# A pairwise-product kernel whose DMAs deal the rows of a tile over the DMA engines in turn

## The chip, the cores and the metric

The kernel runs on one core of a Trainium2 chip. A core has TensorE (PE), VectorE (DVE), ScalarE (ACT), GpSimd (POOL) and SyncE (SP), which work side by side and signal one another through semaphores, a scratch memory (SBUF) of 128 partitions, accumulation memory (PSUM) behind TensorE, and 16 DMA engines that move data between DRAM and SBUF. A DMA that SyncE or ScalarE issues is cut up over these engines. The metric is device time in microseconds from the start to the end of one execution. Before the change three runs gave 504.24, 504.46 and 504.70 us, a median of 504.46 us.

## The reference

For each of 512 samples there are 40 feature vectors of length 128. Each is projected with a 128x128 matrix, and for each of the 780 pairs i < j the projected vectors are multiplied element by element. All is float32.

```
x: (512, 40, 128), W: (128, 128)
I, J = np.triu_indices(40, k=1)
proj = jnp.einsum('bnd,ed->bne', x, W)
out = proj[:, I, :] * proj[:, J, :]        # (512, 780, 128)
```

The input is 10.5 MB and the output 204.5 MB.

## The kernel before

**Tiling.** The 512 samples are four tiles of 128; a sample is one partition. `feats` holds all four tiles (20,480 bytes a partition and tile). The output of a tile is made in ten chunks of 78 pairs, 39,936 bytes a partition. There are three chunk buffers, `products0` to `products2` (`SLOTS`), used in turn by the 40 chunks.

**Loads.** SyncE issues four loads of 2,560 KB at once, the first with a semaphore of its own (L95), the others with one semaphore for the three (L97). ScalarE issues the load of W (L162).

**Projection.** For each tile TensorE goes through 20 groups of two features, from the last features to the first: it transposes two features (L122), ScalarE copies them to SBUF (L168), TensorE multiplies them by the transposed W (L131), and ScalarE copies the result over the features in `feats` (L174). TensorE does tile 0 when the first load has landed, and the other three tiles one after the other when all loads have landed (L151).

**Products.** VectorE makes the chunks in reverse order of the pairs, so that it needs the last features first. For each first feature i there is one multiplication of a broadcast feature with a run of features (L196); 188 instructions in all. Ahead of chunk c, from the fourth on, it waits until the store of chunk c - 3, which used the same buffer, has landed (L191). The last instruction of a chunk counts `chunk_ready` up.

**Stores.** SyncE waits for `chunk_ready` (L103) and issues the chunk's store, 4,992 KB (L104): 128 rows, row p of DRAM from partition p. Two rows of the output lie 780 x 128 x 4 = 399,360 bytes apart in DRAM, and a chunk writes 39,936 contiguous bytes in each. At the end SyncE waits for all stores (L108).

The order of the work is written out by hand: each engine has one program, and the DMAs of SyncE run in the order in which they are issued. The change touches L95, L97 and L104 only.

Of the kernel before, what the change touches and what calls it, by code (L numbers as in the profile page):

```python
# [5 lines left out]
P = 128  # L6
# [5 lines left out]
GROUP = 2  # L12
BANK_FEATURES = 2048 // (4 * DIM)
GROUPS = FEATURES // GROUP

# [4 lines left out]
assert CHUNKS * CHUNK == PAIRS  # L22
assert GROUPS * GROUP == FEATURES and GROUPS % 2 == 0 and GROUP <= BANK_FEATURES

# [9 lines left out]
def chunk_range(k):  # L34
    return PAIRS - (k + 1) * CHUNK, PAIRS - k * CHUNK
# [12 lines left out]
def pairwise_products(nc, x, w, out):  # L48
# [5 lines left out]
    with ExitStack() as ctx:  # L54
        def sbuf(name, shape):
            return ctx.enter_context(nc.sbuf_tensor(name, shape, fp32))
# [4 lines left out]
        def sem(name):  # L61
            return ctx.enter_context(nc.semaphore(name))


        feats = sbuf("feats", [P, tiles, FEATURES, DIM])
# [11 lines left out]
        first_loaded = sem("first_loaded")  # L77

        tiles_loaded = sem("tiles_loaded")
# [8 lines left out]
        chunk_ready = sem("chunk_ready")  # L88
        stored = [sem(f"stored{s}") for s in range(SLOTS)]

        block = ctx.enter_context(nc.Block())

        @block.sync
        def _(sp):
            sp.dma_start(feats[:, 0, :, :], x[0:P, :, :]).then_inc(first_loaded, 16)  # L95
            for tile in range(1, tiles):
                sp.dma_start(feats[:, tile, :, :], x[tile * P:(tile + 1) * P, :, :]).then_inc(tiles_loaded, 16)  # L97

            for tile in range(tiles):
                for k in range(CHUNKS):  # L100
                    low, high = chunk_range(k)
                    c = tile * CHUNKS + k
                    sp.wait_ge(chunk_ready, c + 1)  # L103
                    sp.dma_start(out[tile * P:(tile + 1) * P, low:high, :],  # L104
                                 products[c % SLOTS][:, :, :]).then_inc(stored[c % SLOTS], 16)

            for slot in range(SLOTS):
                sp.wait_ge(stored[slot], 16 * len(range(slot, tiles * CHUNKS, SLOTS)))  # L108
# [9 lines left out]
        def _(pe):  # L118
            def turn(tile, group):
                a, b = group_range(group)  # L120
                for n in range(a, b):
                    last = pe.transpose(turned_ps[group % 2][:, n - a, :], feats[:, tile, n, :], identity[:, :])  # L122
                last.then_inc(group_turned, 1)

            def project(before, group):
                pe.wait_ge(x_turned_ready, before + (group + 1))
                if group >= 2:

                    pe.wait_ge(proj_ready, before + (group - 1))
                for k in range(GROUP):  # L130
                    last = pe.matmul(proj_ps[group % 2][:, k, :], x_turned[group % 2][:, k, :], w_turned[:, :],  # L131
                                     start=True, stop=True)
                last.then_inc(group_projected, 1)

            def last_banks_left(before):
                pe.wait_ge(proj_ready, before + GROUPS)

# [6 lines left out]
            pe.wait_ge(w_ready, 1)  # L144
            for group in range(1, GROUPS):
                turn(0, group)
                project(0, group - 1)
            project(0, GROUPS - 1)
            last_banks_left(0)

            pe.wait_ge(tiles_loaded, 16 * (tiles - 1))  # L151
            for tile in range(1, tiles):
                turn(tile, 0)
                for group in range(1, GROUPS):
                    turn(tile, group)
                    project(tile * GROUPS, group - 1)
                project(tile * GROUPS, GROUPS - 1)
# [64 lines left out]
```

## Time and profile before

| | |
|---|---|
| Median of three runs | 504.46 us |
| Profiled execution, its own time | 504.4 us |
| Its span, first to last instruction | 502.6 us |
| DMA | 215.12 MB, 428 GB/s over the span |
| VectorE busy | 432.0 us (86%) |
| TensorE busy | 63.2 us (13%) |
| ScalarE busy | 54.1 us (11%) |
| Mean granted TensorE clock | 0.578 of full |

The profile is of one execution. Its span leaves out 1.8 us around the first and the last instruction, which the device time holds. A row of the chain of waits gives what the time was spent on, followed back from the end; "waited for" names what ended an engine's idle time. The DMA share is the mean busy share of the 16 DMA engines, and as packets are counted a short stretch can show slightly over 1. The time to landing of a DMA runs from its issue to its semaphore, and so holds the time in which it stood behind earlier DMAs.

### The profile page before, as it was taken

What the parts mean: (1) busy time and instruction counts of PE and PEld (TensorE: products, weight loads), DVE (VectorE), ACT (ScalarE), POOL (GpSimd) and SP (SyncE); (2) the same over time, 40 slices, a digit from 0 to 9 for tenths busy, and PEclk for the clock granted to TensorE, in tenths of its full rate; (3) what the DMA queues carried; (4) which work ended last, traced back from release to release, by engine and by line L of the source; (5) the groups of instructions that cost most, each with busy time, mean ns of one, the idle gap of its engine ahead of it and who ended that gap; (6) DMA issues with size and microseconds to landing.
All of it is one profiled execution on the core that took longest, in us unless ns stands there. A gap on an engine that the chain in (4) does not pass through costs nothing.

```text
span 502.6 us, 1469 instructions
## 1 busy us (share of the span) xinstructions
PE 63.2 (13%) x481; PEld 57.6 (11%) x481; DVE 432.0 (86%) x188; ACT 54.1 (11%) x162; POOL 0.7 (0%) x6
## 2 busy tenths in 40 slices
PE   1999990000000000000000000000000000000000
PEld 1988890000000000000000000000000000000000
DVE  0899999999999999999999889999999998999900
ACT  1788880000000000000000000000000000000000
POOL 0000000000000000000000000000000000000000
PEclk9999996555555555555555555555555555555555
DMA  8999999999999999999999999999999999999998
GB/s 354 427 442 424 435 424 418 448 413 449 416 448 413 451 420 448 416 448 416 448 416 448 416 448 416 445 423 442 426 439 426 432 430 432 432 432 432 432 432 359
DMA packets 6487, 215.12 MB, mean 428 GB/s; under 512 B 720, under 2 KB 848, under 8 KB 848
## 3 DMA queue, kind: packets, MB, share of 16 engines
q1 hardware_dynamic: 6336, 214.96, 99.4%
q10 hardware_dynamic: 144, 0.07, 0.0%
q8 instruction: 4, 0.07, 0.0%
q14 instruction: 3, 0.02, 0.0%
HBM read 10.55 MB, written 204.47 MB: 428 GB/s over the span
## 4 chain that ended last, share of the span: by engine, by line
DMA 55%; DVE 37%; DVEq 1%; PE 1%; issue 0%; ACT 0%
DMA out_dram<-products 53%; DVE products L196 37%; DMA w_in<-in_L_rec_W_dram 2%; DVEq L54 1%; PE proj_ps L131 1%; PE turned_ps L122 0%; PE w_ps L140 0%; ACT feats L174 0%
## 5 line engine op out<-in xcount | busy, mean ns | idle before, releaser
L196 DVE TENSOR_TENSOR products<-feats 128x1664 f32<-128x1664 f32 (+32 forms) x188 | 432.0, 2365 | 45.6 <-DMA out_dram<-products 30.7
L131 PE MATMUL proj_ps<-w_turned,x_turned 128*128 128x128 f32 x320 | 55.0, 296 | 0.8 <-ACT x_turned L168 0.7
L131 PEld LDWEIGHTS proj_ps<-w_turned,x_turned 128*128 128x128 f32 x320 | 43.5, 197 | 5.3 <-ACT x_turned L168 1.9
L122 PE MATMUL turned_ps<-identity,feats 128*128 128x128 f32 x160 | 31.5, 284 | 1.4 <-ACT feats L174 1.4
L174 ACT COPY feats<-proj_ps 128x256 f32<-128x256 f32 x80 | 29.8, 372 | 10.3 <-PE proj_ps L131 5.0
L168 ACT COPY x_turned<-turned_ps 128x256 f32<-128x256 f32 x80 | 29.9, 378 | 2.2 <-PE turned_ps L122 2.0
L122 PEld LDWEIGHTS turned_ps<-identity,feats 128*128 128x128 f32 x160 | 20.9, 148 | 2.3 <-ACT feats L174 2.0
L140 PE MATMUL w_ps<-identity,w_in 128*128 128x128 f32 x1 | 0.4, 443 | 10.5 <-DMA w_in<-in_L_rec_W_dram 10.5
L164 ACT ACT_TABLE_LOAD x1 | 1.3, 1283 | 1.2 <-PEq L211 1.2
L140 PEld LDWEIGHTS w_ps<-identity,w_in 128*128 128x128 f32 x1 | 0.2, 182 | 10.4 <-issue 10.4
L164 ACT COPY w_turned<-w_ps 128x128 f32<-128x128 f32 x1 | 0.3, 265 | 8.5 <-PE w_ps L140 8.5
L114 POOL TENSOR_SCALAR_AFFINE_SELECT identity<-identity 128x128 f32<-128x128 f32 x1 | 0.3, 292 | 0.2 <-POOL identity L112 0.2
L112 POOL MEMSET identity<- 128x128 f32 x1 | 0.2, 204 | 0.3 <-POOLq L211 0.3
L211 POOL MEMSET const-bfloat16-1.0<- 128x1 bf16 x1 | 0.1, 101 | 0.0
L211 POOL MEMSET const-uint8-127<- 128x1 uint8 x1 | 0.1, 101 | 0.0
L211 POOL MEMSET const-float32-0.0<- 128x1 f32 x1 | 0.1, 98 | 0.2 <-issue 0.2
L211 POOL MEMSET const-float32-1.0<- 128x1 f32 x1 | 0.1, 98 | 0.0
## 6 DMA issues: line engine op xcount, KB each, us to landing
out_dram<-products SPq DMA_DIRECT2D x40, 4992.0 KB, 24.6
feats<-in_r_x_dram SPq DMA_DIRECT2D x4, 2560.0 KB, 17.9
w_in<-in_L_rec_W_dram ACTq DMA_DIRECT2D x1, 64.0 KB, 9.6
```

The source lines that it names most:

```text
L54: with ExitStack() as ctx:
L112: pool.memset(identity[:, :], 0.0).then_inc(identity_zeroed, 1)
L114: pool.affine_select(out=identity[:, :], in_=identity[:, :], compare_op=ALU.not_equal, fill=1.0, base=0, pattern=[[-1, P]], channel_multip ...
L122: last = pe.transpose(turned_ps[group % 2][:, n - a, :], feats[:, tile, n, :], identity[:, :])
L131: last = pe.matmul(proj_ps[group % 2][:, k, :], x_turned[group % 2][:, k, :], w_turned[:, :], start=True, stop=True)
L140: pe.transpose(w_ps[:, :], w_in[:, :], identity[:, :]).then_inc(w_in_ps, 1)
L164: act.copy(w_turned[:, :], w_ps[:, :]).then_inc(w_ready, 1)
L168: act.copy(x_turned[group % 2][:, :, :], turned_ps[group % 2][:, 0:GROUP, :]).then_inc(x_turned_ready, 1)
L174: act.copy(feats[:, tile, a:b, :], proj_ps[group % 2][:, 0:GROUP, :]).then_inc(proj_ready, 1)
L196: last = dve.tensor_tensor(products[c % SLOTS][:, place:place + count, :], feats[:, tile, i:i + 1, :].broadcast_to([P, count, DIM]), feats ...
L211: nc = _bacc.Bacc("TRN2", target_bir_lowering=False, num_devices=1)
```

## The change

The three DMA lines of SyncE take their DRAM side through a new function `dealt`. It views the 128 rows of a tile as 8 times 16 and puts the 16 outside: index e (0 to 15) is the slowest, then r (0 to 7), and the row is e + 16r. The SBUF side still runs over the 128 partitions. So partition 8e + r holds row e + 16r of the tile, in the loads and in the stores alike. As both use the same order, the output lands in the rows to which it belongs; nothing between the load and the store depends on which sample a partition holds. Bytes, number of DMAs, row lengths and semaphores stay.

```diff
+DMA_ENGINES = 16
+SHARE = P // DMA_ENGINES
...
+        def dealt(dram, tile):
+
+            rows = dram[tile * P:(tile + 1) * P, :, :]
+            return rows.rearrange("(r e) n d -> e r n d", r=SHARE, e=DMA_ENGINES)
+
...
-            sp.dma_start(feats[:, 0, :, :], x[0:P, :, :]).then_inc(first_loaded, 16)
+            sp.dma_start(feats[:, 0, :, :], dealt(x, 0)).then_inc(first_loaded, 16)
             for tile in range(1, tiles):
-                sp.dma_start(feats[:, tile, :, :], x[tile * P:(tile + 1) * P, :, :]).then_inc(tiles_loaded, 16)
+                sp.dma_start(feats[:, tile, :, :], dealt(x, tile)).then_inc(tiles_loaded, 16)
...
-                    sp.dma_start(out[tile * P:(tile + 1) * P, low:high, :],
+                    sp.dma_start(dealt(out, tile)[:, :, low:high, :],
                                  products[c % SLOTS][:, :, :]).then_inc(stored[c % SLOTS], 16)
```

On SyncE, over the whole program, this is what stands there with the change (+) and before (-); a row ends with the shape of the side that is written.

```order
-L95 DMA feats<-in_r_x_dram 128x5120
-L97 DMA feats<-in_r_x_dram 128x5120 x3
-L104 DMA out_dram<-products 128x9984 x40
+L105 DMA feats<-in_r_x_dram 128x1x5120
+L107 DMA feats<-in_r_x_dram 128x1x5120 x3
+L114 DMA out_dram<-products 16x8x9984 x40
```

No DMA is moved, added or removed. What differs is the form: the written side of a store was 128 rows and is now 16 times 8 rows, and the SBUF side of a load, still 128 partitions, carries a third step. On the other engines only line numbers differ.

## Rows read from the trace of the kernel before

**Rows 1.** The page's part 1: busy us, share of the span, instructions.
```profile
span 502.6 us, 1469 instructions
...
PE 63.2 (13%) x481; PEld 57.6 (11%) x481; DVE 432.0 (86%) x188; ACT 54.1 (11%) x162; POOL 0.7 (0%) x6
```

**Rows 2.** The DMA view: GB/s in 40 slices, packets, bytes, share of 16 engines.
```profile
GB/s 354 427 442 424 435 424 418 448 413 449 416 448 413 451 420 448 416 448 416 448 416 448 416 448 416 445 423 442 426 439 426 432 430 432 432 432 432 432 432 359
DMA packets 6487, 215.12 MB, mean 428 GB/s; under 512 B 720, under 2 KB 848, under 8 KB 848
...
q1 hardware_dynamic: 6336, 214.96, 99.4%
```

**Rows 3.** Waits of VectorE: us in total, times, longest.
```profile
DVE products L196 <- DMA out_dram<-products: 30.7, 31, 1.3
DVE products L196 <- ACT feats L174: 14.8, 3, 13.5
```

**Rows 4.** The chain that ended last: start us, us, what.
```profile
218.84 0.02 issue
218.86 10.71 DVE products L196 x3
229.57 0.02 issue
229.58 24.67 DMA out_dram<-products
254.25 0.02 issue
```

**Rows 5.** Busy time by stretch: stretch, length, engines' busy us (instructions), PE clock, DMA share, GB/s.
```profile
0.00:11.00 11.00, 0.55 (x3) 0.50 (x3) 0.00 (x0) 1.35 (x2) 0.70 (x6) 1.00 0.85 339
11.00:26.00 15.00, 15.00 (x104) 14.11 (x103) 11.17 (x12) 11.36 (x35) 0.00 (x0) 1.00 1.00 430
...
90.00:150.00 60.00, 0.00 (x0) 0.00 (x0) 56.56 (x29) 0.00 (x0) 0.00 (x0) 0.50 0.99 428
150.00:200.00 50.00, 0.00 (x0) 0.00 (x0) 45.94 (x19) 0.00 (x0) 0.00 (x0) 0.50 1.01 435
...
450.00:490.00 40.00, 0.00 (x0) 0.00 (x0) 25.36 (x8) 0.00 (x0) 0.00 (x0) 0.50 1.00 432
490.00:502.60 12.60, 0.00 (x0) 0.00 (x0) 0.00 (x0) 0.00 (x0) 0.00 (x0) 0.50 0.83 358
```

**Rows 6.** The stores' issues on SyncE: ns min/median/max; time from issue to landing.
```profile
L104 SPq DMA_DIRECT2D out_dram<-products x40: 332/332/348, 26.3 to 477.5; - x40
...
DMA to landing us min/median/max: 14.7/24.6/24.8
```

**Rows 7.** SyncE's issues in order of time: start us, us.
```profile
0.74 0.38 SPq L95 DMA_DIRECT2D feats<-in_r_x_dram  x1
1.17 1.71 SPq L97 DMA_DIRECT2D feats<-in_r_x_dram  x3
26.35 451.52 SPq L104 DMA_DIRECT2D out_dram<-products  x40
```

**Rows 8.** Waits for the first tile and W: TensorE and SyncE.
```profile
PE w_ps L140 <- DMA w_in<-in_L_rec_W_dram: 10.5, 1, 10.5
...
SPq L108 <- DMA out_dram<-products: 12.6, 1, 12.6
```

## The prediction

> **What bounds the kernel now.** I read part 1 of the page first: VectorE is busy for 432.0 of 502.6 us, TensorE for 63.2 [rows 1]. VectorE is the busiest compute engine and yet has holes. The DMA view gives the bound: the queue of SyncE holds the 16 DMA engines for 99.4% of the span, and after the first slice the rate stays near 432 GB/s to the end [rows 2]. The waits agree: VectorE waits 31 times for a store to land, 30.7 us in total, so 0.99 us each [rows 3]. It makes a chunk in 432.0 / 40 = 10.8 us [rows 1]; a store is 4,992 KB = 5.112 MB, which at 432 GB/s takes 11.83 us. The difference, 1.03 us, is the wait.
>
> The chain of waits has to be read with the three buffers in mind. It alternates 10.7 us of VectorE with 24.7 us of DMA [rows 4], as if VectorE had a third of the path. But one such period is 254.25 - 218.84 = 35.4 us, which is three stores of 11.8 us. A store lands 24.6 us after its issue (median, [rows 6]), some 12.8 us of which it stands behind the one ahead. The DMA engines never run dry; a faster VectorE would gain nothing, and the time is bytes by rate: 215.12 MB / 432 GB/s = 498.0 us. The rest of the span, 4.6 us, is start and end: in the first 11 us the engines are busy 0.85 of the time, which leaves 1.65 us, and in the last 12.6 us 0.83, which leaves 2.1 us [rows 5]; what remains is rounding of the rate. The profiled execution's own time is 504.4 us, 1.8 us over its span and within 0.1 us of the median of the runs, 504.46 us. So I make the sum from 498.0 + 4.6 + 1.8.
>
> **What is special in the rate.** 432 GB/s over 16 engines is 27.0 GB/s each, and a row of 39,936 bytes takes an engine 1.48 us. The rate is the same when DRAM is read and SBUF written (430 GB/s at 11 to 26 us) as when SBUF is read and DRAM written (428 to 435 later) [rows 5]. [...]
>
> **The change part by part.**
>
> *Bytes, DMAs and row lengths* stay: 44 DMAs of 128 rows. Cost 0. The order on the compute engines stays too.
>
> *The issue on SyncE.* The access pattern has one step more on each side (the order rows above). A store's issue takes 332 ns [rows 6], the first load's 0.38 us, the three others 1.71 us or 0.57 us each [rows 7]. For the new form no row has a time; I bound it by minus 0.3 us (it cannot gain more than it takes) and by plus 0.6 us, as if it grew by the longest issue there is. For the 40 stores the 12.8 us in which a store stands behind the one ahead hide this; if the growth passed 12.8 us the engines would run dry, which nothing suggests. Only the first load's issue is on the path: I take +0.3 us.
>
> *The place of the rows in DRAM.* If engine e serves the e-th sixteenth of each side, it now touches rows e, e + 16, ..., so that at one moment the 16 engines work in rows that are neighbours (399,360 bytes apart) and not 8 rows apart. What could be gained is what the rate lacks of its best: the stretch from 90 to 490 us has 428 to 435 GB/s [rows 5]. If all of the 498.0 us ran at 435, they would be 215.12 / 0.435 = 494.5 us, a gain of 3.5 us. The same size is my lower bound for a loss, if neighbouring rows disturb each other. A worse one, down to the slowest slice but the first and last, 413 GB/s [rows 2], would be 520.9 us of flow, +22.9 us. That slice's low value only alternates with a high one, so I take 0 for this term and keep -3.5 and +22.9.
>
> *Which partitions an engine serves.* This is the term that decides. Before, both sides of a DMA are 128 rows, and whatever fixed rule deals them to the engines keeps all 16 fully busy. [...]
>
> [...]
>
> *In step or not.* [...] At the end the engines leave 2.1 us idle on average, part of it the last landing [rows 5], so they are apart by under 1 us or 0.7 row; I take 0.2 row. The factor is (16 - 0.4) / 8 = 1.95.
>
> **Sum.** 498.0 x 1.95 = 971.1 us of flow, + 4.6 us start and end, + 1.8 us outside the span, + 0.3 us issue: 977.8, so 978 us. A lag of 0 gives 1,002.7 us; a lag of 0.7 row 917 us. VectorE's 10.8 us a chunk then lie fully under a store of 23.1 us. The wait for the first tile and W, 10.5 us [rows 8], grows to about 19 us, also under DMAs that are already queued, since the other loads keep the engines busy.
>
> **The rivals.**
>
> *A. The engines' share of partitions doesn't change, or paths aren't shared.* Then 504.4 + 0.3 = 504.7 us. For it: loads and stores already run flat at 432, and byte counts are equal. Against: the shape by which the work can be cut has changed on one side.
>
> *B. The paths are shared, but the engines fall out of step.* [...] A lag of two rows as a mean gives 498.0 x 1.5 + 6.7 = 754 us; a quick escape costs one DMA or two at half rate, 2 x 11.8 = 24 us: 528 us. For it: the rate in slices before alternates between 416 and 448 [rows 2], so engines are not in lock-step. Against: with three buffers a leader can't run away for long; it waits for the next store, which all engines start together.
>
> *C. Neighbouring rows suit DRAM better.* This ends on the other side: the place is DRAM while all 40 stores write, the price up to 3.5 us of gain, less 0.3 for the issue: 501 us. It decides if the partition cut costs nothing and the low stretches of 428 to 431 GB/s are DRAM's. Against: the rate barely has room.
>
> *D. Neighbouring rows suit it worse, or the issue costs more than its cover.* 506 to 528 us, by the +22.9 us above.
>
> **How the numbers follow.** Forecast (paths shared, in step): 0.38. B: 0.19. A: 0.25. C: 0.09. D: 0.09. Under about 1 us (0.2%) a measurement of this kernel can't tell a change from none. Faster is C, 0.09; same is A, 0.25; slower the rest, 0.66. The forecast's own range is 917 to 1,003 us. The range that leaves out no more than 2 in 10 has to reach down to A: from 503.5 to 1,006 us, which leaves out most of C and a pair of engines that is worse than in step. It is wide because the two ends of one unknown, 0 and +498 us, are all that rows allow.
>
> **What would show it.** Right: GB/s near 220 in all slices, loads too; DMA share still near 1, since packets last longer; the median time to landing near 48 us; waits of VectorE for stores 31 or more times at about 12 us. The first tile landing near 19 us rather than 10 would show it alone, before any store. Wrong: slices at 432 and landing at 24.6 us mean A; a rate that starts at 220 and climbs means B; slices steadily at 435 with a span near 499 mean C. Store issues on SyncE of more than 332 ns show the longer form by itself; if the slices dip between stores, the cover of 12.8 us was gone.

## The result, and the profile after

The changed kernel takes 718.1 us (median of six runs, 707.57 to 735.16) against 504.35 us (six runs, 503.99 to 504.70). The ratio is 1.412, 95% interval 1.409 to 1.415; it leaves out the runs above 1.5% over the fastest, and for this kernel their spread of 4% is its own, as will be seen. The forecast was 978 us. The direction was right; the loss, 42% by the medians of all runs, is less than half of what was forecast.

The page of the changed kernel, its parts 1, 2 and 3 [rows 1, 2]:

```profile
span 711.1 us, 1469 instructions
...
PE 64.7 (9%) x481; PEld 58.8 (8%) x481; DVE 432.5 (61%) x188; ACT 54.3 (8%) x162; POOL 0.7 (0%) x6
...
DMA  9999999999999999999999999999999999999981
GB/s 206 203 241 275 228 255 264 270 288 312 341 369 359 362 393 398 350 344 359 371 341 319 353 366 323 270 279 288 292 317 306 272 276 308 297 301 310 335 303 58
...
q1 hardware_dynamic: 6336, 214.96, 96.7%
```

The compute engines work as long as before. The DMA engines are again busy throughout, with the same number of packets and bytes, but the same busy time moves less: 206 GB/s at the start, a climb to 398, then up and down between 270 and 370. A busy DMA engine is thus no sign of a full rate. The waits of VectorE grow from 31 of 0.99 us [rows 3] to 37 of 5.9 us:

```profile
DVE products L206 <- DMA out_dram<-products: 219.1, 37, 18.2
DVE products L206 <- ACT feats L184: 19.7, 3, 18.4
```

In the chain of waits, a store's piece was 24.7 us before [rows 4]; now it changes from one to the next (start us, us, what):

```profile
275.11 0.02 issue
275.14 10.78 DVE products L206 x4
285.91 0.02 issue
285.93 30.35 DMA out_dram<-products
...
512.62 47.07 DMA out_dram<-products
```

The stretches answer to [rows 5]; the load stage runs at half of its 430 GB/s, and the last stretch shows engines that are done long before others (share 0.72):

```profile
11.00:26.00 15.00, 10.36 (x68) 9.60 (x69) 6.27 (x9) 7.25 (x22) 0.00 (x0) 1.00 1.03 216
26.00:42.00 16.00, 6.73 (x55) 6.03 (x53) 16.00 (x11) 6.09 (x19) 0.00 (x0) 0.85 0.98 206
...
250.00:300.00 50.00, 0.00 (x0) 0.00 (x0) 39.88 (x15) 0.00 (x0) 0.00 (x0) 0.50 0.99 383
...
450.00:500.00 50.00, 0.00 (x0) 0.00 (x0) 32.58 (x10) 0.00 (x0) 0.00 (x0) 0.50 1.00 280
...
650.00:711.10 61.10, 0.00 (x0) 0.00 (x0) 15.81 (x5) 0.00 (x0) 0.00 (x0) 0.50 0.72 242
```

Issue, landing and the first tile [rows 6, 7, 8]:

```profile
L114 SPq DMA_DIRECT2D out_dram<-products x40: 537/538/586, 31.3 to 671.4; - x40
...
DMA to landing us min/median/max: 27.4/37.9/62.4
```
```profile
0.74 0.67 SPq L105 DMA_DIRECT2D feats<-in_r_x_dram  x1
1.46 1.97 SPq L107 DMA_DIRECT2D feats<-in_r_x_dram  x3
```

**Where the time is.** The trace's packet records give the sum. A store packet (one row, 39,936 bytes) lasted 1,483 ns on average before and 1,993 ns after; each engine has 320 of them: 0.5107 us x 320 = 163.4 us. A load packet went from 781 to 1,544 ns, 32 an engine: 24.4 us. The rest of the span, in which an average engine has no packet, went from 3.2 to 23.9 us: 20.7 us. Together 208.5 us, which is 711.1 - 502.6. And the mean hides two kinds: after, 57% of the store packets last under 1.55 us and 27% over 2.6 us; before, 99.3% are under 1.55 and none is over 2.6. The rest after, 16%, lie between, as of an engine that is slowed for a part of a row. So most of the time an engine runs at its full rate or at about half of it.

### The profile page after: what moved, and what is told of

Same layout as the page of the kernel before. It is cut to its first block, busy times and chain, and to the rows that moved or that the text cites. A ratio compares the mean times of both kernels' runs of the same rounds, so it can differ in the third digit from the quotient of the medians.

```text
span 711.1 us, 1469 instructions
## 1 busy us (share of the span) xinstructions
PE 64.7 (9%) x481; PEld 58.8 (8%) x481; DVE 432.5 (61%) x188; ACT 54.3 (8%) x162; POOL 0.7 (0%) x6
## 4 chain that ended last, share of the span: by engine, by line
DMA 65%; DVE 23%; another core or an unknown queue 5%; DVEq 1%; PE 1%; issue 0%; ACT 0%
DMA out_dram<-products 63%; DVE products L206 23%; DMA feats<-in_r_x_dram 2%; DVEq L59 1%; PE proj_ps L141 0%; PE turned_ps L132 0%; ACT feats L184 0%
## 5 line engine op out<-in xcount | busy, mean ns | idle before, releaser
L132 PEld LDWEIGHTS turned_ps<-identity,feats 128*128 128x128 f32 x160 | 21.3, 151 | 34.8 <-issue 20.7
## 6 DMA issues: line engine op xcount, KB each, us to landing
out_dram<-products SPq DMA_DIRECT2D x40, 4992.0 KB, 37.9
```

## The experiments

**Which DMAs.** Two kernels undo the change in the stores or in the loads.

```diff
# loads_dealt: stores as before
-                    sp.dma_start(dealt(out, tile)[:, :, low:high, :],
+                    sp.dma_start(out[tile * P:(tile + 1) * P, low:high, :],
...
```

> Only the four loads are dealt, the stores take 128 rows in their plain order (the output's rows are permuted within a tile). Paths shared because each engine gets 8 neighbouring partitions: the loads run at about 206 to 220 GB/s instead of 430, the first tile lands near 15 us, all loads near 51 us after about 26, and every store then takes 11.8 us again: +24 us for 10.5 MB, some 528 us, with all store packets near 1.48 us. DRAM placement as the cause: reads need not suffer as writes do, so anything from 504 to 528 us. A longer issue as the cause: 505 us.

Measured: 528.43 us (four runs, 527.89 to 528.88), ratio 1.048 (1.046 to 1.049). The GB/s row of its page has four slices at half rate, and then the full rate at once, as the expectation has it:

```profile
GB/s 204 201 222 227 434 432 435 429 437 434 437 437 437 434 421 437 430 430 430 434 437 434 437 437 434 437 434 437 437 434 437 421 437 425 430 434 437 434 437 306
```

Reads of DRAM suffer as the writes do (a load packet takes 1,540 ns here and 781 before; the first 128 store packets of stores_dealt below take 2,946 ns on average, where 1,483 is the mean before), and the loss ends with the dealt form. The longer issue is not the cause: dealt loads cost 24 us with four issues of 0.3 us more at most (0.62 us for the first against 0.38), and six_buffers_dealt below issues 80 stores at 538 ns each and still runs at 428 GB/s.

```diff
# stores_dealt: loads as before
-            sp.dma_start(feats[:, 0, :, :], dealt(x, 0)).then_inc(first_loaded, 16)
+            sp.dma_start(feats[:, 0, :, :], x[0:P, :, :]).then_inc(first_loaded, 16)
...                                    # the other three loads likewise
```

> Only the 40 stores are dealt, the loads are plain (output rows permuted within a tile). Shared paths: the loads run at 430 GB/s and land as before, and the loss comes with the stores, which start more or less in step: 680 to 715 us, with store packets in two clusters near 1.48 and 2.95 us. DRAM placement as the cause gives the same total, but one broad cluster of packets. If the collision of the loads is what brings the stores into step, it would be well under 680.

Measured: 720.98, 597.12, 714.31 and 709.81 us; two runs lie in the expected range, one 6 us above it and one far below. The loads run at 389 GB/s over their 26 us and the first stores fall to 230 (stretches of its trace):

```profile
0.00:26.00 26.00, 14.90 (x109) 13.63 (x110) 11.03 (x12) 13.08 (x38) 0.70 (x6) 1.00 0.93 389
...
42.00:65.00 23.00, 21.59 (x172) 19.35 (x171) 16.69 (x7) 18.44 (x57) 0.00 (x0) 1.00 0.99 230
```

In the first of the runs, whose trace was kept, the packets fall into the two clusters: 49% under 1.55 us, 35% over 2.6 us. One run of four at 597 us, with the same program, says that something undecided by the program sets the loss.

**The rows in DRAM or the form of the cut.** Two kernels separate them. The first keeps 16 times 8, but the 8 are neighbouring rows, in reverse:

```diff
-            return rows.rearrange("(r e) n d -> e r n d", r=SHARE, e=DMA_ENGINES)
+            return rows.rearrange("(e r) n d -> e r n d", r=SHARE, e=DMA_ENGINES)[:, ::-1, :, :]
```

> The DRAM side keeps the form 16 times 8, but partition 8e + r holds row 8e + 7 - r, so that an engine stays within its 8 neighbouring rows and the 16 engines are 8 rows apart. Shared paths from the form of the cut: as slow as the changed kernel, 690 to 740 us, since the order of rows in DRAM doesn't matter. DRAM placement (16 engines in neighbouring rows) as the cause: back to about 504 to 506 us.

Measured: 706.09, 669.56, 735.44 and 735.81 us, as slow as the changed kernel (one of the four below the expected 690), with 58% and 26% of the packets in the two clusters. The second keeps 128 rows in one step and spreads them four times as far in DRAM:

```diff
+        def every(dram, tile):
+            return dram.rearrange("(p t) n d -> t p n d", t=tiles)[tile]
...
-                    sp.dma_start(out[tile * P:(tile + 1) * P, low:high, :],
+                    sp.dma_start(every(out, tile)[:, low:high, :],
...                                    # the loads likewise
```

> The form stays 128 rows, but tile t holds the samples t + 4p, so that neighbouring partitions are 1.6 MB apart in the output instead of 0.4 MB; the output is the reference's. Shared paths from the form of the cut: no change, 504 to 505 us. DRAM placement as the cause (the distance between the rows that are written at one time matters): clearly off 504 us, one way or the other.

Measured: 504.08 us (ten runs) against 504.28, ratio 0.9995 (0.9986 to 1.0005). Here 448 us of its trace:

```profile
42.00:490.00 448.00, 31.80 (x252) 28.61 (x251) 404.32 (x168) 27.69 (x85) 0.00 (x0) 0.54 1.00 432
```

So the loss follows the form of the cut and not the place in DRAM. The changed kernel's own order of rows was not run without its form; but free_run below writes to just these rows, and from 250 to 550 us it does so at 427 to 435 GB/s, the rate of the kernel before.

**Does a lag part the pairs?** Between the loads and the stores, two copies within DRAM, one of 12 x 4 rows and one of 4 x 4 rows of 39,936 bytes, go on the same queue (lag_four; lag_eight has `range(2)`, so each copy twice). The stores are dealt, the loads plain:

```diff
+            for n, engines in enumerate((12, 4)):
+                for part in range(1):
+                    sp.dma_start(spare_out[n, part, 0:engines, 0:4, 0:CHUNK * DIM],
+                                 spare_in[n, part, 0:engines, 0:4, 0:CHUNK * DIM]).then_inc(lagged, 16)
```

> Stores dealt, loads plain (output rows permuted within a tile), and between loads and stores two copies within DRAM that put work of 4 rows on 12 engines and of 4 rows more on 4 engines (left-over data, not part of the output). If the pairs are engines e and e + 4 and copies of 12 and 4 rows run on the first 12 and 4 engines, every pair starts the stores four rows apart and never meets: the rate starts near 430 GB/s instead of 232, and if a lag stays what it is, all stores run so and the time is 504 + about 12 = 516 us. If lags wander by themselves, the rate starts at 430 and sinks, 560 to 680 us. If the pairing is another one, nothing of it: about 720 us.

> As the run with a lag of four rows, but with 8 and 8 rows. A pair that is 8 rows apart is again on the same path at the same time, so the stores start at about 232 GB/s in spite of twice the delay, and the time is that of stores dealt alone plus 24 us, some 700 to 745 us. If any lag at all helps (for instance because leaders simply get out of the way), it would be as fast as or faster than the lag of four.

Measured with four rows: 547.28, 679.73, 529.71 and 698.14 us; with eight: 738.46, 733.02, 770.67 and 739.99 us. The stretches from 42 to 100 us, first with four rows, then with eight:

```profile
42.00:65.00 23.00, 21.59 (x172) 19.37 (x171) 16.72 (x7) 18.45 (x58) 0.00 (x0) 1.00 1.01 375
65.00:100.00 35.00, 10.48 (x86) 9.53 (x84) 23.99 (x9) 9.52 (x30) 0.00 (x0) 0.68 0.99 385
```
```profile
42.00:65.00 23.00, 21.59 (x172) 19.36 (x171) 5.80 (x3) 18.46 (x58) 0.00 (x0) 1.00 1.04 301
65.00:100.00 35.00, 11.04 (x91) 10.07 (x89) 15.13 (x6) 9.94 (x31) 0.00 (x0) 0.70 0.94 260
```

Twice the delay undoes most of what the single one gives: 301 and then 260 GB/s, where four rows have 375 and 385. That fits collisions with a period of 8 rows, as many as an engine has of one store (11.8 us at 1.48 us a row); that two engines are then on one path, as the expectation has it, is a reading of these rates. In the trace of lag_four the first copy lands in 12 parts at 33.2 to 34.6 us and the second in 4 parts at 39.6 to 40.2, so I take it that four engines start the stores 8 rows late, eight 4 rows late and four at once. Which engines they are no record says, and so these runs don't show which engines slow one another. The rate started at 375 to 385 rather than 430, and only one run (529.71 us) came near the 516 us that were expected if the lags stayed as they were. The trace kept is of the run of 547.28 us; that the runs of 680 and 698 us lost the lag on their way is not shown. With runs this far apart the rate at the start is the firmer sign: 375 to 385 GB/s, where stores_dealt had 230 to 250.

**Does the sharing itself move the lags?** Here, with dealt stores and plain loads, no engine ever waits for VectorE, since all 40 stores read three finished buffers and the other 37 chunks are left out:

```diff
-                    sp.wait_ge(chunk_ready, c + 1)
+                    if c == 0:
+                        sp.wait_ge(chunk_ready, SLOTS)
...
-            for tile in range(tiles):      # VectorE
+            for tile in range(1):
                 seen = 0
-                for k in range(CHUNKS):
+                for k in range(SLOTS):
```

> Stores dealt, loads plain; VectorE makes only the first three chunks, and SyncE then issues all 40 stores from these three buffers without waiting (37 stores write the wrong products, and rows are permuted). No engine ever waits for another. If the lags move because of the sharing itself, the rate starts near 232 GB/s once the stores begin near 50 us and climbs, as in the changed kernel, with packets near 1.48 and 2.95 us. If the lags move only because a leader has to wait for the next store (three buffers), the rate stays near 232 to 250 GB/s to the end: some 50 + 40 x 22.5 = 950 us.

Measured: 601.43 and 600.65 us. The stretches of its trace:

```profile
65.00:100.00 35.00, 10.72 (x88) 9.75 (x86) 0.00 (x0) 9.76 (x30) 0.00 (x0) 0.72 0.98 230
100.00:150.00 50.00, 0.00 (x0) 0.00 (x0) 0.00 (x0) 0.00 (x0) 0.00 (x0) 0.50 0.99 264
150.00:200.00 50.00, 0.00 (x0) 0.00 (x0) 0.00 (x0) 0.00 (x0) 0.00 (x0) 0.50 1.00 314
200.00:250.00 50.00, 0.00 (x0) 0.00 (x0) 0.00 (x0) 0.00 (x0) 0.00 (x0) 0.50 0.99 392
250.00:300.00 50.00, 0.00 (x0) 0.00 (x0) 0.00 (x0) 0.00 (x0) 0.00 (x0) 0.50 1.00 432
...
450.00:500.00 50.00, 0.00 (x0) 0.00 (x0) 0.00 (x0) 0.00 (x0) 0.00 (x0) 0.50 0.99 427
```

It starts at half rate, climbs for some 200 us, reaches 432 GB/s and stays there. So the sharing is not even: the likely reading is that one of a pair gains until the two no longer meet, and that nothing moves them then. The climb needs no waits. What the changed kernel has besides, the falls from 398 to 270, must come with something that is missing here: the waits, VectorE's work beside the stores, or the dealt loads. The last two are in six_buffers_dealt below, which has no falls.

**Do waits for a buffer throw the lags back?** The changed kernel and the kernel before with two buffers, and with six of half the size (`SLOTS = 2`; `SLOTS = 6` and `CHUNK = 39`).

> The changed kernel with two chunk buffers instead of three. Lags thrown back by the wait for a buffer: an engine four rows (5.9 us) ahead ends its last issued store 5.9 us before or after the chunk's 10.8 us of VectorE are over, has to wait, and starts the next store together with its partner. So the pairs stay in step: about 45 us of loads and first chunks, then 40 stores at some 23.6 us, 940 to 1,000 us, store packets mostly near 2.95 us. If waiting for buffers doesn't matter for the lags, only VectorE's exposed time is added to the changed kernel: 720 to 800 us.

> The kernel before with two chunk buffers: the control for the run above. A store of 11.8 us and its latency of about 2 us then meet 10.8 us of VectorE for the other buffer: 12.8 to 13.5 us a chunk, 540 to 560 us, store packets still near 1.48 us. So two buffers alone cost 7 to 11%, and what the dealt form loses beyond that is the lags' doing.

> The changed kernel with six chunk buffers of 39 pairs: the same bytes in the buffers, 80 stores of half the size. Engines may be apart by about 22 us (29.6 us of later stores less 7.4 us of chunk and latency) instead of 10.7 us, and four rows of lag are now 3 us instead of 5.9. If waits for buffers throw the lags back, the pairs part in some 50 to 100 us after the loads and mostly stay apart: 530 to 600 us. If not, the size and number of buffers don't matter: about 700 to 740 us.

> The kernel before with six chunk buffers of 39 pairs: the control. The same bytes at the same rate, twice the number of completions: 503 to 508 us.

| chunk buffers | plain | dealt | loss |
|---|---|---|---|
| 2 of 78 pairs | 517.85 us | 812.87 us (803.74, 822.00) | 57% |
| 3 of 78 pairs | 504.35 us | 718.1 us | 42% |
| 6 of 39 pairs | 507.65 us | 543.22 us (542.04 to 546.85) | 7% |

The GB/s of two buffers dealt, then of six buffers dealt:

```profile
GB/s 199 212 279 232 252 264 271 271 263 279 271 269 273 285 281 283 277 267 263 269 293 269 273 273 261 259 271 295 295 277 287 299 273 287 293 291 267 259 271 179
```
```profile
GB/s 199 218 218 252 312 325 398 426 427 430 433 432 425 428 430 425 427 434 433 428 425 428 425 425 433 431 431 427 428 424 425 428 433 433 428 426 427 425 427 279
```

With two buffers the rate never gets over 300. With six it reaches 426 in about 95 us and never falls again, and the runs agree within 1%. The same bytes lie in the buffers in the two lower rows of the table, so it is not the memory that differs; it is how many stores can be under way and how long a row takes, and these two change together with six buffers. Both expectations for two buffers missed in size. Dealt, 804 and 822 us lie between the two cases that were named, at the edge of the one in which waiting doesn't matter for the lags (720 to 800). The packets decide between them: their mean is 2,303 ns instead of 1,993, and 47% last over 2.6 us instead of 27%. Over the 320 packets of an engine the 310 ns are 99 us, and the spans differ by 91: the whole loss against three buffers is longer packets, and none of it is VectorE's exposed time. Plain, a chunk cost 0.34 us more instead of 1 to 1.7: a store landed 13.2 us after its issue, 1.4 us over its 11.8 us of data where I had taken 2, and 1.4 + 10.8 us is only 0.4 over 11.8.

**The landings show it directly.** Each store lands in sixteen parts, which I take for one from each of the 16 engines (the copies of 12 x 4 and 4 x 4 rows above land in 12 and 4), and the trace has the time of each part, without the engine's number (no view prints them). How far the last part lies behind the first tells how far the engines are apart; and a part that has landed before the next store is even issued belongs to an engine that had nothing left to do.

| kernel | last part behind the first | issues that found such an engine, engines in all |
|---|---|---|
| before | 1.1 to 2.6 us in all 40 stores | none |
| free_run | 1.2 us, growing to 26.0 by the 13th store, then 26.0 to 26.2 | none |
| six_buffers_dealt | 1.5 us, growing to 11.9 by the 5th of 80 stores, then 11.8 to 12.0 | none |
| changed kernel | 1.8 us, growing to 18.9 by the 9th store, then 11.6 to 32.4 | 11 of 39, 25 |
| two_buffers_dealt | 1.8 us, later 4.6 to 11.4 | 15 of 39, 23 |

Without sharing the engines stay together; with it they part, and stay parted where none ever runs dry. In the changed kernel the leaders do run dry, and the largest cases, with 3 to 5 engines, are each followed by a fall within three stores: from 19.4 to 11.6 us, 22.4 to 13.1, 28.6 to 15.6 and 32.4 to 20.9. So waiting does take back the lead. The distance of all sixteen is not that of a pair, though, and the rate doesn't follow it step by step: after the first such wait, at about 218 us, it still rose to 398 GB/s.

**Half-size DMAs in the plain form.**

```diff
-                    sp.dma_start(out[tile * P:(tile + 1) * P, low:high, :],
-                                 products[c % SLOTS][:, :, :]).then_inc(stored[c % SLOTS], 16)
+                    for h in range(0, P, 64):
+                        sp.dma_start(out[tile * P + h:tile * P + h + 64, low:high, :],
+                                     products[c % SLOTS][h:h + 64, :, :]).then_inc(stored[c % SLOTS], 16)
...                                    # the waits for a slot count 32 instead of 16
```

> The kernel before, but each store is two DMAs of 64 partitions (0 to 63, then 64 to 127), each in the plain form. If an engine gets a run of 4 neighbouring partitions in each, two engines are on one path all the time and no lag can part them: store packets all near 2.95 us, about 217 GB/s, 26 + 40 x 23.6 = 970 us or up to 1,000. If a DMA of 64 partitions uses only the 8 engines of its own half, packets stay at 1.48 us and the two halves run side by side: about 505 to 520 us. Lag without shared paths: no change, 504 us.

Measured: 672.59 and 565.68 us; both expected cases missed. The packets of the first two DMAs last 2.87 us on average, 1.94 times the 1.48 us of before, so engines slow one another in rows that stand in DRAM as in the kernel before, and within 64 partitions: the parts of the first DMA land at 38.7 to 40.4 us, those of the second at 49.6 to 51.7. But the rate climbs from 217 to 419 GB/s, and falls again:

```profile
GB/s 372 363 217 235 251 252 276 300 326 360 398 405 405 412 419 362 360 386 405 367 352 374 352 310 295 319 319 357 260 269 264 283 255 291 308 305 307 321 305 110
```

So it does not hold, as the first case had it, that no lag can part them. Why the rate climbs is not shown.

## Why the prediction was wrong

- *What bounds the kernel*: right. DMA time is the time, and a lower rate went straight into it.
- *Which partitions an engine serves*: right in its effect, the deciding term: engines slow one another, and where they are in step a packet takes twice as long. loads_dealt shows it at its full price: 1,540 ns a packet instead of 781, 206 to 220 GB/s forecast, 201 to 227 measured; over all DMAs that is the forecast's +498 us, the 498.0 us of flow once more. near_rows, every_fourth and the 432 GB/s of free_run exclude the place of the rows in DRAM. Half the rate reads as engines that meet two by two; which partitions an engine serves, which engines meet and where, no run shows.
- *In step or not*: this step failed. It took one lag for the whole kernel, "I take 0.2 row", from the end of the kernel before. free_run shows lags growing from the sharing alone, from landings 1.2 us apart to 26 us, until the rate is full. The factor, (16 - 0.4) / 8 = 1.95, takes it that 0.2 row of lag saves 0.4 of the 16 row-times of two engines in step, and so for any lag; no run shows this term. What the runs showed in its place is the mean store packet, 1,993 ns over 1,476 ns, the median of the packets under 1.55 us: a factor of 1.35, made of 57% of packets under 1.55 us and 27% over 2.6. The loads, whose sixteen parts still land within 0.5 to 1.6 us of each other, came out as forecast.
- *Rival B* named what the runs then showed, "the engines fall out of step", and its price for a lag of two rows, 754 us, is the nearest number of the prediction. Its factor of 1.5 is the same term with two rows, which nothing in the trace gave; that it comes near the 1.35 measured is luck. What it gave against itself was also true: "with three buffers a leader can't run away for long". The two act against one another, and the time is their balance, between 601 us without waits and 813 us with two buffers. I gave it 0.19, having no row on how two engines share; the likeliest case should have been this one.
- *The issue*: the first load's issue grew from 0.38 to 0.67 us, as the +0.3 us taken; a store's from 332 to 538 ns, hidden.
- *The rows' place in DRAM*: 0 was right as far as it was tested: 504.08 us against 504.28 in every_fourth, and 432 GB/s on the dealt rows in free_run.
- *A slip in the sum*: by its own term a lag of 0.7 row is a factor of 1.825 and 916 us, not 917; nothing hangs on it.
- *The signs to look for*: loads near 220 GB/s came; stores near 220 in all slices didn't; landing 37.9 us, not 48; waits 37 of 5.9 us, not 12; "a rate that starts at 220 and climbs means B", and so it was. The first tile landed at 15.6 us, not 19. It had landed at 10.2 us before, 6.1 us of which are its 2,560 KB at 430 GB/s; doubling these alone gives 16.3. The 10.5 us of [rows 8], which the prediction doubled, are the wait for W; it fell to 2.7 us.

**What stays open.** Why one of two engines gains is not shown. That waits for a buffer throw lags back is shown by the number of buffers, by free_run and by the landings of all sixteen engines, not by watching a pair. Where the engines meet is not shown: packets grow alike for loads and stores (from 781 to 1,540 ns in loads_dealt, from 1,483 to 2,946 ns in the first 128 store packets of stores_dealt), and the place in DRAM makes no difference (504.08 us against 504.28 in every_fourth), but no run looks at a path by itself. Which engines slow one another is not shown either.

## What to carry to other kernels

The form of a DMA's access pattern can set its rate, with the same bytes, rows and partitions. In this kernel a DRAM side of 16 times 8 rows beside 128 partitions, or DMAs over 64 partitions, made engines slow one another (down to 203 GB/s in the changed kernel and to 217 with DMAs over 64 partitions, where the kernel before has 430). Keep 128 rows in one step on both sides (0.4 or 1.6 MB between the rows made no difference: 504.28 and 504.08 us), and look at GB/s and not at the DMA's busy share, which stayed at 0.98 to 1.03 from 11 to 650 us. Where such a form is needed, more and smaller buffers let the engines drift apart (7% lost instead of 42%), and a time that varies by several per cent from run to run with the same program can be a sign of engines in and out of step.

## What the runs showed of the hardware that was not expected

- Engines that slow one another part by themselves: 230 GB/s at 65 to 100 us, 432 from 250 us on, with the landings of a store drawn out from 1.2 to 26 us, if nothing holds them (free_run).
- W, 64 KB on ScalarE's queue, landed after 1.9 us instead of 9.6 us where the loads are dealt, and after 10.2 us where only the stores are. The first load's issue takes 0.67 us instead of 0.38 there, and W's starts at the same time, 0.73 us; why W lands sooner is not shown.
- After dealt loads the plain stores ran at 1,478 ns a row on average instead of 1,483, some 1.6 us over the kernel. The cause was not looked for.
